# One more step of lag for the softmax chain in a pass over graph edges

**Profile.** The page is one execution under the profiler, slowest core; times in us unless marked ns, Lnnn a source line. Parts: engine busy times, 40 slices in busy tenths (PEclk is TensorE's granted clock), DMA queues, the critical chain, the costliest instruction groups (busy, mean ns, idle before and its releaser), DMA issues.

```text
span 2556.8 us, 38642 instructions
## 1 busy us (share of the span) xinstructions
PE 2028.0 (79%) x10608; PEld 1501.3 (59%) x10608; DVE 1799.1 (70%) x4736; ACT 1483.0 (58%) x4969; POOL 1215.1 (48%) x1220
## 2 busy tenths in 40 slices
PE   5999998975887888888888888888888765702999
PEld 4765554544666666666666666666666544601666
DVE  8957765544888887888888888878888674627121
ACT  5745554553666776676676767766766574610222
POOL 2233344335655565555656656655555413560221
PEclk9999999997999999999999999999999887955999
DMA  6758879986887777777878878877887938820111
GB/s 224 253 200 325 324 315 287 358 345 198 266 255 247 250 246 240 249 251 241 252 246 257 255 245 257 263 230 250 259 258 235 201 81 276 275 109 19 51 56 36
DMA packets 272209, 587.07 MB, mean 230 GB/s; under 512 B 45659, under 2 KB 186209, under 8 KB 265339
## 3 DMA queue, kind: packets, MB, share of 16 engines
q0 software_dynamic: 93936, 387.70, 46.4%
q1 hardware_dynamic: 178059, 196.89, 23.9%
HBM read 407.88 MB, written 176.99 MB: 229 GB/s over the span
## 4 chain that ended last, share of the span: by engine, by line
PE 46%; DVE 22%; issue 11%; ACT 8%; another core or an unknown queue 7%; DMA 3%; DVEq 2%; SPq 1%; POOL 0%; POOLq 0%; ACTq 0%
PE bank L882 9%; PE bank L712 6%; PE bank L871 6%; ACT arena L1249 5%; PE bank L847 5%; PE bank L1035 3%; PE bank L1046 3%; PE bank L691 3%; DVE arena L1865 2%; DVE arena L1855 2%; PE bank L562 2%; PE bank L773 2%; DVE arena L1941 2%; DMA arena<-chunk_rel 2%
## 5 line engine op out<-in xcount | busy, mean ns | idle before, releaser
L2225 POOL DMA_INDIRECT arena<-table,arena x880 | 866.5, 985 | 632.0 <-PE bank L882 388.9
L1249 ACT ACTIVATE arena<-arena 128x64 f32<-128x64 f32 x3520 | 858.4, 339 | 0.0
L882 PE MATMUL bank<-arena 128*128 128x260 f32 x1760 | 495.8, 422 | 61.1 <-issue 31.9
L882 PEld LDWEIGHTS bank<-arena 128*128 128x128 f32 x1760 | 340.7, 206 | 163.4 <-issue 73.6
L1855 DVE TENSOR_TENSOR arena<-bank,arena 128x512 f32<-128x512 f32 x440 | 300.9, 685 | 154.3 <-remote 70.6
L871 PE MATMUL bank<-arena 128*128 128x256 bf16 x2640 | 337.9, 279 | 4.7 <-issue 4.7
L871 PEld LDWEIGHTS bank<-arena 128*128 128x128 bf16 x2640 | 259.0, 100 | 68.2 <-issue 9.9
L1865 DVE TENSOR_REDUCE arena<-arena 128x16 f32<-128x1024 f32 x220 | 265.8, 1208 | 11.9 <-DVE arena L1855 0.5
L562 PE MATMUL bank<-arena 128*128 128x128 f32 (+1 forms) x643 | 126.0, 304 | 158.1 <-issue 52.3
L712 PE MATMUL bank<-arena 64*128 64x512 f32 x832 | 209.8, 620 | 23.5 <-DVE arena L1594 13.0
L847 PE MATMUL bank<-arena 128*128 128x256 f32 (+1 forms) x800 | 192.7, 384 | 14.6 <-issue 14.6
(11 more groups left out here) (306 smaller groups left out, 2972.2 us busy)
## 6 DMA issues: line engine op xcount, KB each, us to landing
arena<-q_parts SPq DMA_DIRECT2D x440, 192.0 KB
arena<-chunk_rel SPq DMA_DIRECT2D x220, 128.0 KB
arena<-table,arena POOLq DMA_INDIRECT x880
xl_and_sum<-arena SPq DMA_DIRECT2D x13, 1024.0 KB
node_rows<-arena SPq DMA_DIRECT2D x24, 512.0 KB, 6.8
arena<-in_x SPq DMA_DIRECT2D x12, 512.0 KB, 6.8
xn<-arena SPq DMA_DIRECT2D x12, 512.0 KB, 7.2
xT<-arena SPq DMA_DIRECT2D x12, 512.0 KB, 6.7
```

What stands on the lines that cost most here:

```text
L882: ins = TE.matmul(bank[b][:, 0:AW], lhsT=so[p % 2][:, c % 2, j, :], rhs=ring[:, c % NR, j, EX0:EX0 + AW], start=j == 0, stop=j == HALF - 1)
L1249: ins = A.activation(seg, seg, ACT.Copy, scale=rows[:, EX0 + h:EX0 + h + 1])
L2225: G.indirect_dma_start(ring[:, i % NR, j, :], None, d_tab_rows[0:N * R, :], bass.IndirectOffsetOnAxis(ap=idxE[:, g, j, c:c + 1], axis=0)). ...
```

**Starting point.**

| what | value |
|---|---|
| median of 3 runs | 2583.57 us (2581.01 to 2591.91) |
| profiled execution, its own time | 2558.01 us |
| span of the profiled execution | 2556.8 us |
| mean granted TensorE clock | 0.921 |
| PE busy | 2028.0 us (79%) |
| DVE busy | 1799.1 us (70%) |
| ACT busy | 1483.0 us (58%) |
| POOL busy | 1215.1 us (48%) |

**Reference program.**

```python
k, q, v = typed_matmul(h, ...)                       # 6250 x 4 heads x 64
q_att = einsum('nhd,rhde->rnhe', q, relation_att)
v_msg = einsum('nhd,rhde->rnhe', v, relation_msg)
score = sum(q_att[etype, col_idx] * k[row_idx], -1) * (relation_pri[etype] / SQRT_DK)
m     = segment_max(score, col_idx)
ex    = exp(score - m[col_idx])
denom = segment_sum(ex, col_idx)
agg   = segment_sum((ex / denom[col_idx])[..., None] * v_msg[etype, row_idx], col_idx)
```

**Change tried.**

`weigh`, `scatter` and `add_chunk` stand one step later. The turn of the carry stands behind `scatter` in the second step of a group's successor and no longer ahead of it; the shift of the rows stands at the end of that step; the exponent, the turn of the weights and their copy into the ring stand in the third step and no longer in the second. The exponent is put ahead of the mixer's first piece of work, the copies behind it.

```diff
-WEIGH_LAG, SUM_LAG, ADD_LAG = 5, 6, 7
+WEIGH_LAG, SUM_LAG, ADD_LAG = 6, 7, 8
...
@@ TensorE's loop
             if at_ == 0 and 1 <= g <= SG:
                 turn_scores(g - 1)
-            if at_ == 1 and 1 <= g <= SG:
-                turn_carry(g - 1)
+            if at_ == 2 and 1 <= g <= SG:
+                turn_weights(g - 1)
             next(work, None)
             if p >= SUM_LAG:
                 scatter(p - SUM_LAG)
             if at_ == 0 and 1 <= g <= SG:
                 turn_ends(g - 1)
             if at_ == 1 and 1 <= g <= SG:
-                turn_weights(g - 1)
+                turn_carry(g - 1)
             next(work, None)
...
@@ ScalarE
         def group_weights(g):
             A.wait_ge(shifted, g + 1)
             A.activation(ex_row[g % 2], ex_row[g % 2], ACT.Exp).then_inc(ex_rows, 1)
+
+        def put_weights(g):
             A.wait_ge(ex_turned, g + 1)
             A.wait_ge(scored, last_of(g) + 1)
...
             g, at_ = divmod(p, PG)
+            if at_ == 2 and 1 <= g <= SG:
+                group_weights(g - 1)
             next(work, None)
-            if at_ == 1 and 1 <= g <= SG:
-                group_weights(g - 1)
+            if at_ == 2 and 1 <= g <= SG:
+                put_weights(g - 1)
             if WEIGH_LAG <= p < NPAIR + WEIGH_LAG:
                 weigh(2 * (p - WEIGH_LAG))
...
@@ VectorE's loop
             if at_ == 0 and 1 <= g <= SG:
                 row_tops(g - 1)
-            if at_ == 1 and 1 <= g <= SG:
-                shift_rows(g - 1)
             if p < NPAIR:
                 score(p)
...
             if at_ == 0 and 1 <= g <= SG:
                 chain_rows(g - 1)
             next(work, None)
+            if at_ == 1 and 1 <= g <= SG:
+                shift_rows(g - 1)
```

**Forecast.** No engine was taken as saturated: PE and DVE, each busy about 85%, and the waits between them set the step. The terms -30 + 5 + 47 = +22 us gave 2606 us, range 2545 to 2670.

**Effect.** Change in run time: +1.5%.

The changed kernel took 2622.32 us (median; 2598.66 to 2630.82), the kernel before 2581.69 us beside it. The ratio is 1.0147, with a 95% interval of 1.0111 to 1.0183: slower by about 1.5%, or 38 us. The ratio is worked out from all runs; the quotient of the two medians is 1.0157.

A forecast was written before the change was run, and what follows sets the result against it.

The forecast's parts named there:

- waits taken back: PE's waits before the carry and weights' turns and DVE's before its product for PE shrink: about -30 us over the pass.
- one more step to fill and drain the pipe: At the ends of the pass, the later stages add one step of filling and draining: +5 us.
- gathers of rows that come late: POOL's gathers into the ring wait a step longer for sums, losing lead, so DVE waits for rows: +47 us.
- the reading of one row: DVE's 4.84 us wait before its products was read as a late gather, with a landing that took 19 us.

**Why the prediction was right in the outcome and wrong in the cause.**

The forecast was 2606 us, slower, within 2545 to 2670; measured were 2622.32 us and a ratio of 1.0147 (1.0111 to 1.0183), about +38 us. The side and the range held, but by luck: the sum behind the forecast was -30 us for waits taken back, +5 us for one more step to fill and drain the pipe, and +47 us for gathers of rows that come late because their ring is freed a step later. The last term is false, and without it the sum says 25 us faster.

**The gathers (+47 us).** In the kernel before, with nothing changed but that POOL waits for the sums of one pair later, the time was 1.0001 of before (0.9966 to 1.0036). And the changed kernel with a ring of 22 chunks instead of 20, which gives the gathers the old lead again and leaves one weight of the mixer out for the room, stayed at 1.0215 (1.0140 to 1.0290). The lead is the time that a pair's gathers have: here from the start of its last gather to the moment at which DVE is free for its first product. From 760 to 1960 us it fell from a median of 18.5 us before to 12.2 us in the changed kernel, and its shortest from 15.2 to 8.6 us; the runs show that it was to spare at both lengths. The step that failed was the reading of one row: a DVE wait of 4.84 us, ended by "remote" in the profile, was taken for a gather that needed 19 us to land. Within 0.11 us of its end ACT and SyncE were released too, on waits that PE ends, and no gather. "remote" names a releaser that the profile could not tell; by itself it is no evidence for a DMA. The Trainium skill ("Perfetto Trace Analysis", the section on the per-instruction lifecycle) says that waits on semaphores and their propagation lie outside the windows that a profile shows. The trace agrees in so far as DVE and SyncE went on about 3 us behind the modelled end of the record that they wait for. That it was the propagation is not shown by any run here.

**The main cause: PE held by the weights' turn.** The change puts PE's turn of the weights right behind the spreading of the queries in a group's third step. It needs DVE's shift, which stands at the end of DVE's step before, and ACT's exponent. DVE trails PE, and ACT has its mixer work and weighing ahead of the exponent, so PE stands: 79.6 us in the 1200 us from 760 to 1960 us, up to 6.7 us at once, where before the same turn, then behind the sums, it stood 23.0 us. All that is queued behind waits with it, and DVE's wait for the next queries grew from 40.8 to 60.7 us in the same stretch. With that one turn moved behind the sums of its step and all else of the change kept, the kernel took 2574.20 us, 1.0008 of before (0.9967 to 1.0049), where the change as made has 1.0147. The one position is worth 1.4%, about 36 us, nearly the whole loss. PE was busy 5.70 us of a step with the turn early and 5.71 us with it late, but idle 1.29 and 1.04 us, so this is waiting and not a slower clock.

**The waits taken back (-30 us).** The carry's turn behind the sums did end PE's wait there (45.2 us in 1200 before). The prediction's fault was to count the wait before the weights' turn as one that gets shorter, where it went from 23.0 to 79.6 us in 1200. The order of the new loop shows this without a run: the turn that waits for another engine was taken from behind the sums and set ahead of them. How much the moved turns can give is open. From the lags alone (1.0116) to the full change with the weights' turn behind the sums (1.0008) is -1.1%, about -28 us, which is near the forecast term. But that is a gain over a kernel that had just lost 1.2%, and against the kernel before nothing was gained. Both turns' waits are gone there (68.2 us of 1200 before), yet PE's idle time of a step is 1.04 us against 1.10: most of it came back at the mixer's transposes (67.7 to 93.6 us in 1200) and the sums (41.7 to 71.5 us). So the nearness of the two sizes may be chance.

**One more step (+5 us).** From the last product to the last addition the pass took 2.7 us longer (31.8 against 29.1). But the kernel before with nothing changed but the three lags (weighing, sums and additions each one step later) lost 1.2% (1.0078 to 1.0154), about 30 us, and the prediction had no term for that. The lag of the additions moved DVE's scaling of the accumulator into a group's first step, ahead of the row maxima. With the scaling left out, the lags gained 0.8% (0.9944 against 1.0026), so the loss came with the scaling. That its new place is the reason fits this, but was not tried by itself. The additions' lag was read as a delay only, not as a change of which step of the group carries DVE's extra work.

In all: lags +1.2%, moved turns -1.1%, the weights' turn ahead of the sums +1.4%, by the ratios of three kernels. They add up to the measured 1.5% by construction, as each is the step from one kernel to the next, so the sum is no further evidence. The first two kernels were run in one set and the change as made in another, each against the kernel before in its set.

**What to carry to other kernels.**

Where engines run copies of one loop in order, a cross-engine turn belongs where its input is already there when the engine comes to it: write for each wait which step and place of the other engine ends it, and put independent work ahead of it, not behind. A lag that is not a whole group moves periodic extra work (a rescale, a load of addresses) to another step of the group; look at what it then stands in front of. A wait whose releaser is unknown to the profile is given a cause only when its neighbours on other engines agree with it, and a kernel that takes one step of lead away and nothing else tells whether that step of a ring's depth is worth anything.

**What the runs showed of the hardware that was not expected.**

At one place of the trace before, three engines that wait for PE went on within 0.11 us of each other (1168.66 to 1168.77), over 3 us behind the modelled end of the queries' record (1165.4), for which DVE and SyncE wait, and about 1.6 us behind that of the mixer's products (1167.1), for which ACT waits. How often this happens was not counted.

The granted TensorE clock differed a little between kernels with the same instructions. From 760 to 1960 us it was 0.95 before with PE busy 1003.57 us, 0.93 in the changed kernel with PE busy 978.09 us and more and longer waits, and 0.94 in the kernel with the weights' turn behind the sums with 1015.32 us. These three do not order it by PE's busy time alone. From before to after, the mean of a 128x256 bf16 matmul of the queries went from 279 to 282 ns and of a 128x260 f32 matmul of the sums from 422 to 427 ns, 6.0 and 3.7 us of busy time over their 2640 and 1760 instructions; all of PE's busy time went from 2028.0 to 2046.9 us. The kernel with the weights' turn behind the sums had 2052.0 us of it and did not lose time.
